# Output bias: from four TensorE matmuls a unit to an addition on GpSimd

## What was changed

GpSimd adds the bias `bo` (f32, the same row on all 128 partitions) to each half of the residual rows, in steps 5 and 6 of a unit. The bias matmul of each output piece and VectorE's preparation of `bo3` and `ones` are gone; the first `mixT` matmul of a piece now starts the accumulation. `v_y1` waits for GpSimd's addition and no longer for the load itself. `bo` now stays alive through the attention part, so some small buffers are placed elsewhere.

```diff
@@ buffers (cut) @@
-        ("cols", 4, F32), ("scale2", 8, F32), ("cst", 8, F32), ("bst", 24, F32), ("ymv", 2, F32),
-        ("yq", 4, F32), ("yrs", 1, F32), ("omv", 8, F32), ("ors", 4, F32)])
+        ("cols", 4, F32), ("bst", 24, F32), ("ymv", 2, F32),
+        ("yq", 4, F32), ("yrs", 1, F32)])
...
-        ("bo3", 1024, BF16), ("ones", 128, BF16), ("wgl", 128, BF16), ("wgr", 128, BF16),
...
+        ("th", 2048, BF16), ("wrout", 2048, BF16), ("wo", 8192, BF16), ("res", 2048, F32), ("bo", 1024, F32),
+        ("wgl", 128, BF16), ("wgr", 128, BF16),
...
+    for name, w, under in (("scale2", 8, "nmax"), ("cst", 8, "rr"), ("omv", 8, "lst")):
+        sb[name] = nc.alloc_sbuf_tensor_at(name, [128, w], F32, offset=where[under])
...
@@ t_o @@
         if u == 0:
             e.wait_ge(sm["w_o"], 16)
-            e.wait_ge(sm["v_bo"], 1)
-        e.matmul(pf(bk), A("ones"), A("bo3")[:, h * 512:(h + 1) * 512], start=True, stop=False)
         e.wait_ge(sm["v_mix"], 4 * u + 4)
         for c in range(8):
             mm = e.matmul(pf(bk), A("mixT")[:, c * 256 + g * 128:c * 256 + (g + 1) * 128],
                           A("wo")[:, c * 1024 + h * 512:c * 1024 + (h + 1) * 512],
-                          start=False, stop=(c == 7))
+                          start=(c == 0), stop=(c == 7))
...
@@ v_bo, called in unit 0, step 1 @@
-        e.memset(A("ones"), 1.0)
-        e.memset(A("bo3"), 0.0)
-        rest = A("bo")
-        for n in range(3):
-            part = A("th")[:, n % 2 * 1024:(n % 2 + 1) * 1024]
-            e.tensor_copy(part, rest)
-            e.drain()
-            op = e.tensor_copy(sb["bo3"].ap()[32 * n:32 * n + 1, :],
-                               sb["th"].ap()[32 * n:32 * n + 1, n % 2 * 1024:(n % 2 + 1) * 1024])
-            if n < 2:
-                left = A("d")[:, n * 1024:(n + 1) * 1024]
-                e.tensor_tensor(left, rest, part, ALU.subtract)
-                e.drain()
-                rest = left
-        op.then_inc(sm["v_bo"], 1)
...
@@ v_y1 @@
         e.wait_ge(sm["t_o"], 4 * u + i + 1)
-        e.wait_ge(sm["res_ld%d" % g], (u + 1) * 16)
+        e.wait_ge(sm["g_bo"], 2 * u + g + 1)
         e.tensor_tensor(y, pf(fill_bank("o", i, u)), y, ALU.add).then_inc(sm["v_y1"], 1)
...
@@ gpsimd @@
+    def g_bo(e, u, g):
+        r = A("res")[:, g * 1024:(g + 1) * 1024]
+        e.wait_ge(sm["res_ld%d" % g], (u + 1) * 16)
+        e.tensor_tensor(r, r, A("bo"), ALU.add).then_inc(sm["g_bo"], 1)
...
+                if j == 5 and old:
+                    g_bo(e, v - 1, 0)
                 if j == 6 and v + 3 < NU:
                     g_xb(e, v + 3)
+                if j == 6 and old:
+                    g_bo(e, v - 1, 1)
```

More of the change, by code:

```diff
@@ L219 @@
     "t_sc v_max a_exp t_tr a_pt g_sel t_pv v_nrm t_lt a_lt "
-    "t_ls v_lsub a_lexp v_lp g_lp t_at a_at t_lpv a_lpv t_r v_r t_g a_th g_d v_mix v_bo t_o v_y1 "
+    "t_ls v_lsub a_lexp v_lp g_lp t_at a_at t_lpv a_lpv t_r v_r t_g a_th g_d v_mix g_bo t_o v_y1 "
     "ring0 ring1 ring2 ring3 y1_ld0 y1_ld1 y1_ld2 y1_ld3 y1n_st0 y1n_st1 y1n_st2 y1n_st3 res_ld "
@@ L259, in build_program @@
         ("ident", 128, BF16), ("identf32", 128, F32), ("ones32", 128, F32), ("mcols", 8, F32),
-        ("cols", 4, F32), ("scale2", 8, F32), ("cst", 8, F32), ("bst", 24, F32), ("ymv", 2, F32),
-        ("yq", 4, F32), ("yrs", 1, F32), ("omv", 8, F32), ("ors", 4, F32)])
+        ("cols", 4, F32), ("bst", 24, F32), ("ymv", 2, F32),
+        ("yq", 4, F32), ("yrs", 1, F32)])
     place(base, [
         ("wq", 8192, BF16), ("wk", 8192, BF16), ("wv", 8192, BF16), ("wrq", 2048, BF16),
-        ("xb", 2048, BF16), ("xhT", 4096, BF16), ("qT", 4096, BF16), ("bo", 1024, F32),
+        ("xb", 2048, BF16), ("xhT", 4096, BF16), ("qT", 4096, BF16), ("acc", NCH, F32), ("msum", 8, F32),
+        ("valid", 2, F32), ("hole", 912, F32),
         ("bv", 1024, F32), ("kT", 4096, BF16), ("slab", 4096, F32), ("slab8", 4096, FP8),
         ("wrk", 2048, BF16), ("wrv", 2048, BF16), ("vT", 4160, BF16), ("latmask", 1024, BF16),
-        ("poolT", 1024, BF16), ("newer", 128, U8), ("brv", 256, F32), ("acc", NCH, F32),
+        ("poolT", 1024, BF16), ("newer", 128, U8), ("brv", 256, F32),
         ("pools", 64, F32), ("rkbd", 256, BF16), ("rvbd", 256, BF16), ("rqT", 512, BF16),
@@ L271, in build_program @@
         ("localT", 2048, BF16), ("mixT", 2048, BF16), ("hr", 2048, BF16), ("d", 2048, F32),
-        ("th", 2048, BF16), ("wrout", 2048, BF16), ("wo", 8192, BF16), ("res", 2048, F32),
-        ("bo3", 1024, BF16), ("ones", 128, BF16), ("wgl", 128, BF16), ("wgr", 128, BF16),
-        ("valid", 2, F32), ("bcols", 28, F32), ("nmax", 8, F32), ("rr", 8, F32),
-        ("lst", 24, F32), ("msum", 8, F32)])
+        ("th", 2048, BF16), ("wrout", 2048, BF16), ("wo", 8192, BF16), ("res", 2048, F32), ("bo", 1024, F32),
+        ("wgl", 128, BF16), ("wgr", 128, BF16),
+        ("bcols", 28, F32), ("nmax", 8, F32), ("rr", 8, F32), ("lst", 24, F32)])
     place(base, [
@@ L281, in build_program @@
     for under, name in (("wq", "ys"), ("wk", "ring8"), ("wrq", "xqT0"), ("xhT", "yscr"),
-                        ("bo", "xqTM"), ("kT", "qt"), ("slab", "inner")):
+                        ("acc", "xqTM"), ("kT", "qt"), ("slab", "inner")):
         assert where[under] == where[name], (under, name)
+    for name, w, under in (("scale2", 8, "nmax"), ("cst", 8, "rr"), ("omv", 8, "lst")):
+        sb[name] = nc.alloc_sbuf_tensor_at(name, [128, w], F32, offset=where[under])
+    sb["ors"] = nc.alloc_sbuf_tensor_at("ors", [128, 4], F32, offset=where["lst"] + 32)
     sb["junk"] = nc.alloc_sbuf_tensor_at("junk", [128, 1024], BF16, offset=where["slab8"])
@@ L1067, in v_mix @@
                                2.0, d, ALU.mult, ALU.add).then_inc(sm["v_mix"], 1)
-    def v_bo(e):
-        e.memset(A("ones"), 1.0)
-        e.memset(A("bo3"), 0.0)
-        rest = A("bo")
-        for n in range(3):
-            part = A("th")[:, n % 2 * 1024:(n % 2 + 1) * 1024]
-            e.tensor_copy(part, rest)
-            e.drain()
-            op = e.tensor_copy(sb["bo3"].ap()[32 * n:32 * n + 1, :],
-                               sb["th"].ap()[32 * n:32 * n + 1, n % 2 * 1024:(n % 2 + 1) * 1024])
-            if n < 2:
-                left = A("d")[:, n * 1024:(n + 1) * 1024]
-                e.tensor_tensor(left, rest, part, ALU.subtract)
-                e.drain()
-                rest = left
-        op.then_inc(sm["v_bo"], 1)
     def v_y1(e, u, i):
@@ L1141, in vector_attention @@
                     v_y1(e, v - 2, 3)
-                if v == 0 and j == 1:
-                    v_bo(e)
                 if j == 2:
```

## What the kernel has to compute

```python
def attn(x, ...):
    ...
    mixed = gate * local + (1.0 - gate) * remote_h
    mixed = mixed.transpose(0, 2, 1, 3).reshape(B, S, D)
    return mixed @ out_w + out_b

x = layernorm(x + attn(x, ...))
x = layernorm(x + ffn(x, w_gate, w_up, w_down))
```

## The kernel as it stood

| | |
|---|---|
| time, median of 3 runs | 2344.26 us (2342.46 to 2595.02) |
| profiled execution, its own time | 2341.87 us |
| span of its slowest core (of the 8: 2327.6 to 2340.3) | 2340.3 us |
| TensorE (PE) busy | 2135.9 us, 91% |
| VectorE (DVE) busy | 1678.6 us, 72% |
| GpSimd (POOL) busy | 457.6 us, 20% |
| chain that ended last | PE 72%, DVE 9%, DVE's sequencer 6% |
| `v_y1` in the chain's list | not among the 15 largest lines |
| stretch 500 to 600 us: PE, DVE, ACT, POOL busy | 90.99, 82.24, 61.63, 48.69 us of 100 |
| `affine_select` (L1698, L1700) on POOL | 120 each, 700 and 677 ns mean |

### Its profile

How to read it: one execution, slowest core, us unless ns; L and a number is a source line. 1 busy time by engine, 2 the same in 40 slices (tenths; PEclk the granted TensorE clock), 3 DMA queues, 4 the chain that set the end, 5 groups by cost and what they waited for, 6 DMA issues and landing times.

```text
span 2340.3 us, 42515 instructions; the slowest of 8 cores (2327.6 to 2340.3 us)
## 1 busy us (share of the span) xinstructions
PE 2135.9 (91%) x13474; PEld 1142.4 (49%) x13474; DVE 1678.6 (72%) x2862; ACT 763.5 (33%) x1474; POOL 457.6 (20%) x576
## 2 busy tenths in 40 slices
PE   4788898998999967898999999999999999999997
PEld 3455565665666633343444444444444444444443
DVE  3688777788887886566975865866857857818764
ACT  1476666566666543143201201201201202201100
POOL 0033323454544453032000000000000000000001
PEclk9899999999999987999999999999999999999998
DMA  9867676354555463477352342342333332322323
GB/s 280 216 200 216 204 212 199 102 145 129 148 152 163 154 201 102 142 252 229 106 180 90 136 144 90 132 157 99 140 121 126 127 110 99 135 73 90 126 73 108
DMA packets 91686, 345.77 MB, mean 148 GB/s; under 512 B 10704, under 2 KB 23376, under 8 KB 77136
## 3 DMA queue, kind: packets, MB, share of 16 engines
q1 hardware_dynamic: 58896, 269.05, 34.9%
q10 hardware_dynamic: 27648, 62.93, 7.5%
q0 software_dynamic: 4928, 11.08, 3.2%
HBM read 291.18 MB, written 62.91 MB: 151 GB/s over the span
## 4 chain that ended last, share of the span: by engine, by line
PE 72%; DVE 9%; DVEq 6%; issue 5%; DMA 4%; ACT 2%; POOL 1%; ACTq 1%; SPq 0%; POOLq 0%
PE ps L822 31%; PE ps L874 19%; PE ps L503 7%; PE ps L678 4%; DMA slab<-tff 2%; PE ps L514 2%; DVE pm L1327 2%; DVEq L1065 1%; DVE d L1063 1%; PE ps L525 1%; DVEq L941 1%; PE ps L653 1%; PE ps L580 1%; PE ps L563 1%; PE ps L598 1%
## 5 line engine op out<-in xcount | busy, mean ns | idle before, releaser
L822 PE MATMUL ps<-xqT,ring 128*128 128x512 bf16 x4096 | 901.6, 381 | 20.4 <-DVE inner L1294 9.8
L822 PEld LDWEIGHTS ps<-xqT,ring 128*128 128x128 fp8e4 x4096 | 400.3, 98 | 506.3 <-issue 39.4
L1625 ACT ACTIVATE sg<-ps,mcols 128x512 f32<-128x512 f32 x256 | 175.9, 687 | 1031.7 <-PE ps L822 958.1
L874 PE MATMUL ps<-ring,q 128*128 128x512 fp8e4 x2048 | 445.4, 379 | 1.6 <-ACT xqT L1584 1.6
L1294 DVE TENSOR_TENSOR inner<-sg,ps 128x512 f32<-128x512 f32 x256 | 175.2, 684 | 199.8 <-PE ps L822 176.0
L874 PEld LDWEIGHTS ps<-ring,q 128*128 128x128 bf16 x2048 | 200.0, 98 | 241.4 <-issue 4.3
L1327 DVE TENSOR_REDUCE pm<-inner 128x512 f32<-128x2048 f32 x56 | 206.4, 3686 | 2.4 <-DVE inner L1294 2.4
L1462 ACT ACTIVATE P<-ps,nmax 128x128 bf16<-128x128 f32 x512 | 146.5, 375 | 188.0 <-DVE nmax L942 187.4
L1265 DVE TENSOR_TENSOR qt<-inner,sxbc 128x512 f32<-128x512 f32 x256 | 175.1, 684 | 4.1 <-DVE q L1278 0.5
L1278 DVE TENSOR_SCALAR q<-qt 128x512 bf16<-128x512 f32 x256 | 107.6, 421 | 89.4 <-PE ps L874 89.3
L1739 POOL TENSOR_TENSOR ors<-omv,cols 128x1 f32<-128x1 f32 x32 | 13.1, 410 | 790.7 <-DVE omv L1385 790.7
(11 more groups left out here) (153 smaller groups left out, 2517.8 us busy)
## 6 DMA issues: line engine op xcount, KB each, us to landing
ring<-tape SPq DMA_DIRECT2D x96, 1024.0 KB, 4.9
slab<-tff SPq DMA_DIRECT2D x160, 512.0 KB, 5.3
res<-xin SPq DMA_DIRECT2D x32, 512.0 KB, 5.4
y1d<-res SPq DMA_DIRECT2D x32, 512.0 KB, 5.9
ys<-y1d SPq DMA_DIRECT2D x32, 512.0 KB, 8.2
y1nd<-ys ACTq DMA_DIRECT2D x32, 512.0 KB, 2.9
dslab<-tff ACTq DMA_DIRECT2D x32, 512.0 KB, 6.2
yb<-y1nd SPq DMA_DIRECT2D x32, 512.0 KB, 7.7
```

The costliest lines, as they stand in the source:

```text
L822: mm = e.matmul(pf(bs + og % 4), seg[:, ((og % 8) * 8 + k) * 128:((og % 8) * 8 + k + 1) * 128], xqT(i)[:, k * 512:(k + 1) * 512], start=(k ...
L874: mm = e.matmul(pf(bk + t), A("q2")[:, kk * 512 + t * 128:kk * 512 + (t + 1) * 128], seg[:, (kk % 16) * 512:(kk % 16 + 1) * 512], start=(k ...
L1625: e.activation(A("sg")[:, (c % 2) * 512:(c % 2 + 1) * 512], pf(bank_s(i) + (2 * c) % 4), AF.Silu, scale=A("mcols")[:, 0:1]).then_inc(sm["a ...
```

## Expected

In attention the bound changes within a unit: VectorE mid-unit, TensorE around the output projection. 2344.3 - 10 (matmuls) - 1 (bias splitting) + 1 (VectorE delay) = about 2334 us, 8 times in 10 between 2325 and 2345 us.

## On the chip

The edit cost 1.9% of the run time.

The kernel became slower: 2389.51 us (median of 4 runs, 2388.56 to 2463.58) against 2344.25 us. The ratio is 1.0194, 95% interval 1.0171 to 1.0217, so about 45 us were lost. The executions near 2460 and 2600 us in the spreads of this document ran in a slower state of the chip and are left out of every ratio.

A forecast was written before the change was run, and what follows sets the result against it.

The forecast's parts named there:

- What the removal is worth: Attention part: four bias matmuls a unit gone, about 14 us, 10 us credited; VectorE's bias splitting in unit 0, 1 us credited.
- The size of an addition: On GpSimd: each of 32 additions of 1024 f32 columns takes 2.3 to 2.7 us, some 80 us in all.
- The additions fit: Steps 5 and 6: GpSimd, about half busy, has room for the additions before the sums in step 7 and next step 0.
- through shared access and the next mask: Ways in which GpSimd's additions in steps 5 and 6 can delay VectorE; 1 us charged.
- The strongest way to the other side: In-order GpSimd: each addition or its residual-row wait delays masks or chunks, 0.75 us each, 24 us against 14 gained: 2354 us.

## Looking back

### Why the prediction was wrong

The main cause of the outcome: GpSimd's additions stand in steps 5 and 6 of each unit, where VectorE mixes (`v_mix`, both inputs in SBUF), and while GpSimd reads SBUF these operations are held up. One took 4.47 us beside the addition instead of 0.68 us. With the additions left out the kernel took 2329.4 us, with the same additions in steps 3 and 7, where VectorE doesn't mix, it took 2335.2 us, in steps 5 and 6 2389.5 us. The forecast was 2334 us, 10 us faster; it became 45 us slower.

- *What the removal is worth: 10 us on TensorE, 1 us on VectorE, and the moved buffers cost nothing.* The sum held. Four matmuls of about 0.22 us a unit were read from the chain of waits; without them, without VectorE's preparation, with the moved buffers and without any addition the kernel was 11.4 us faster than before (ratio 0.9951, 95% interval 0.9936 to 0.9966). How the 11.4 us divide among the three wasn't measured.
- *The size of an addition: 2.3 to 2.7 us.* Held: 2.375 us, 75.9 us in all.
- *The additions fit, since GpSimd is about half busy; the delay of VectorE "through shared access and the next mask" is 1 us.* This is the step that failed. Shared access was named, but its price was set without a working, and it measured 57 us (ratio 1.0194 with the additions, 0.9951 without). The additions do fit in GpSimd's time, for they waited 0.3 us in all. But whether they fit had to be asked of VectorE too: which of its operations are due in steps 5 and 6, and from where they read. Three marks of the loss can be seen, the first of which brings about the others: the mixing went from 129.9 us (no addition) to 169.1 us; the output projection's wait for the mixing from 7.1 to 35.7 us; and the projection's matmuls were busy for 137.1 us instead of 120.3 us, TensorE having come out of one such wait, of 3.75 us, at a granted clock of 0.50. The last two make 45 of the 57 us.
- *The strongest way to the other side: GpSimd's order holds back the next mask or weight chunk, 2354 us.* The side was right, the mechanism wrong. With a memset of 1.8 us in place of each addition, which holds GpSimd's queue but reads nothing, the kernel took 2336.2 us. And for the residual rows the additions waited next to nothing, 0.3 us.

The rows for it were there before. The first mixing operation had a minimum of 681 ns and a maximum of 1637, the second 691 and 1825: the same shape at twice the time, while operations that read from PSUM, such as `res<-ps,res`, lay between 676 and 693. Such a spread in a fixed shape asks for what ran beside the long ones. In the kernel before, the first mixing operation of step 4, beside GpSimd's four `g_diff`, took 1.48 or 1.49 us in 12 of 16 units; that of step 5, where GpSimd mostly had nothing to read, took 0.68 us in all 16. Adding GpSimd work in steps 5 and 6 took this quiet away.

The Trainium skill, "SBUF — State Buffer", section "Who interferes with whom", states that a VectorE instruction with two SBUF inputs contends with a GpSimd instruction that reads SBUF, and not with one that only writes it. The runs agree on both: 4.47 us beside the addition, 0.69 us beside the memset. Its section "SBUF: two separate sides" says that whichever starts first has the shared ports for the whole instruction and the other blocks. The trace of the changed kernel shows a wait for more than one instruction, and also for an operation recorded as the earlier one. This mixing operation started 0.13 us ahead of the addition and took 5.30 us, through the addition, the chunk and both masks behind it:

```profile
485.78 5.30 DVE L1067 SCALAR_TENSOR_TENSOR mixT<-hr,d 128x512 bf16<-128x512 bf16 x1
...
485.91 2.36 POOL L1687 TENSOR_TENSOR res<-res,bo 128x1024 f32<-128x1024 f32 x1
```

Here the measurement decides, though GpSimd's recorded starts are rough. In another case, 4.30 us at 542.12 us, only the addition and two masks stood beside it.

The loss set in at unit 6, where GpSimd's weight chunks begin: units 2 to 5 took as long as before, units 6 to 13 took 449.1 us instead of 404.5 us. In unit 5 the mixing operation of step 6 came 3.3 us ahead of the addition and was over in 0.68 us; later they coincide. Why the engines' order in time shifts there, and how much of each wait is owed to the chunk, was not tried and stays open.

### What to carry to other kernels

This is what the one kernel teaches. Before work moves to GpSimd, list what VectorE runs in those steps and which of it has two inputs in SBUF; place the new work beside VectorE's reads from PSUM, and count with the wait of a whole run of GpSimd instructions, not of one. Where the consumer is TensorE, add what it loses to a lower clock after the wait. The same 32 additions cost 5 us in two steps and 57 us in two others, so the step in which an off-path engine works can matter more than whether it has time.

### What was not expected of the hardware

- A VectorE operation of 0.69 us took 5.30 us beside GpSimd's work: it seldom gets in between GpSimd's instructions when these follow without a gap. GpSimd is slowed as well, by less: a mask of 0.63 us took 1.08 us, a weight chunk of 1.12 us took 1.55 us, where they overlap the mixing.
- After 3.75 us in which TensorE stood idle, 16 matmuls ran at a granted clock of 0.50 and took 6.49 us instead of 3.61 us. The wait cost nearly twice its length.
- A drain on GpSimd behind its own DMA issue held the engine for 9.32 us in the case shown, 82.7 us in 13 waits, and made the kernel 2422.0 us; without the drain, and with a memset as long, it took 2336.2 us. What the drain waits for there wasn't isolated.
